# State-space steps: rows swapped and copied to PSUM a step earlier, and a Q projection split around the last step's products

**Profiler page.** The page is one execution under the profiler, slowest core; times in us unless marked ns, Lnnn a source line. Parts: engine busy times, 40 slices in busy tenths (PEclk is TensorE's granted clock), DMA queues, the critical chain, the costliest instruction groups (busy, mean ns, idle before and its releaser), DMA issues.

```text
span 254.6 us, 5102 instructions; the slowest of 8 cores (241.8 to 254.6 us)
## 1 busy us (share of the span) xinstructions
PE 197.9 (78%) x1972; PEld 102.2 (40%) x1972; DVE 206.3 (81%) x347; ACT 160.6 (63%) x241; POOL 165.4 (65%) x256
## 2 busy tenths in 40 slices
PE   0102036666798997899999999699999999999881
PEld 0001004544653465454544755245444444544440
DVE  5899998999847777757699789979997767989873
ACT  2795726955950377947647595599245888777530
POOL 3668988649709888606867877479785585754400
PEclk9999999887999888688888888857888888888899
DMA  5997895000019920400745056700000000010021
GB/s 106 271 333 250 254 284 215 3 5 3 5 33 273 278 104 12 154 3 0 182 147 167 0 166 86 163 1 3 0 0 3 0 1 0 0 44 0 0 80 44
DMA packets 7654, 23.38 MB, mean 92 GB/s; under 512 B 1600, under 2 KB 1728, under 8 KB 6464
## 3 DMA queue, kind: packets, MB, share of 16 engines
q1 hardware_dynamic: 7632, 23.08, 31.3%
HBM read 19.67 MB, written 1.05 MB: 81 GB/s over the span
## 4 chain that ended last, share of the span: by engine, by line
PE 58%; DVE 13%; ACT 9%; issue 8%; POOL 8%; DMA 2%; SPq 0%; POOLq 0%; DVEq 0%; ACTq 0%
PE ps L929 17%; PE ps L1794 10%; PE ps L1064 4%; PE ps L1005 3%; PE ps L1085 3%; PE ps L1782 3%; PE ps L961 3%; PE ps L437 3%; DMA mats<-c_mats 2%; PE ps L1069 2%; PE ps L1019 2%; PE ps L993 2%; ACT w L454 2%; DVE w L686 2%; DVE ps L683 1%
## 5 line engine op out<-in xcount | busy, mean ns | idle before, releaser
L929 PE MATMUL ps<-wi,xT 128*128 128x512 f32 x80 | 44.3, 704 | 0.7 <-ACT xT L1129 0.7
L1794 PE MATMUL ps<-w,wi 128*128 128x512 f16 x128 | 34.6, 436 | 0.0
L169 ACT ACTIVATE slot<-slot,w_inv 128x2048 f32<-128x2048 f32 x12 | 23.6, 2002 | 9.3 <-DVE w_inv L165 9.3
L1737 POOL TENSOR_TENSOR f_u3b<-f_vb,wi 128x512 f32<-128x512 f32 x15 | 19.3, 1287 | 11.6 <-DVE f_vb L1916 6.9
L929 PEld LDWEIGHTS ps<-wi,xT 128*128 128x128 f32 x80 | 16.9, 224 | 18.7 <-issue 17.5
L1794 PEld LDWEIGHTS ps<-w,wi 128*128 128x128 f16 x128 | 13.7, 109 | 19.3 <-issue 18.4
L408 PE MATMUL ps<-va,mats 128*128 128x256 f32 x16 | 6.9, 540 | 16.6 <-DVE va L654 16.6
L1294 DVE TENSOR_REDUCE mneg<-ps 128x4 f16<-128x1024 f32 x16 | 19.0, 1214 | 0.8 <-PE ps L1019 0.8
L437 PE MATMUL ps<-w 128*32 128x32 f32 x512 | 12.0, 214 | 9.5 <-POOL first_of_third L581 4.6
L1170 ACT ACTIVATE PT<-ps 128x1024 f32<-128x1024 f32 x16 | 15.5, 1024 | 2.6 <-PE ps L1085 2.6
L437 PEld LDWEIGHTS ps<-w 128*32 128x32 f32 x512 | 10.9, 125 | 14.1 <-issue 13.3
(11 more groups left out here) (259 smaller groups left out, 565.1 us busy)
## 6 DMA issues: line engine op xcount, KB each, us to landing
slot<-L_ffn_w SPq DMA_DIRECT2D x12, 1024.0 KB, 7.4
wi<-L_attn_W_in SPq DMA_DIRECT2D x4, 768.0 KB, 10.1
f_re<-w SPq DMA_DIRECT2D x4, 288.0 KB, 3.2
f_im<-w SPq DMA_DIRECT2D x4, 288.0 KB, 3.5
wo<-L_attn_W_out SPq DMA_DIRECT2D x1, 1024.0 KB, 6.3
wi<-L_ffn_g SPq DMA_DIRECT2D x1, 1024.0 KB, 10.1
out<-X SPq DMA_DIRECT2D x4, 256.0 KB, 2.0
small<-s4d_c SPq DMA_DIRECT2D x1, 512.0 KB, 5.1
```

Source lines behind the costliest of these rows:

```text
L169: act.activation(self.piece(i), self.piece(i), ACT.Tanh, scale=self.inv[:, w:w + 1]).then_inc(self.squashed, 1)
L929: ins = pe.matmul(ps[:, bank, :], xT[:, k, tok], wi[:, k, cols], start=(k == 0), stop=(k == KD - 1))
L1737: pool.tensor_tensor(u3[:, cols], v[:, cols], g3[:, cols], ALU.mult).then_inc(K["f_u3"], 1)
L1794: ins = pe.matmul(ps[:, 2 * i + j % 2, :], qT[:, t, i, k, :], wT[:, k, 512 * j:512 * j + 512], start=(k == 0), stop=(k == KD - 1))
```

**Starting point.**

- time, median of 2 runs: 257.37 us (257.34 to 257.4)
- time of the profiled execution: 256.38 us
- span of its slowest core (of 241.8 to 254.6): 254.6 us
- busy: PE, DVE, ACT, POOL: 197.9, 206.3, 160.6, 165.4 us
- shares of the chain that ended last: PE, DVE, ACT, issue, POOL, DMA: 58%, 13%, 9%, 8%, 8%, 2%
- one `r1` operation of a step on DVE (L679): 0.95 us
- one `t1` or `t2` operation of a step on POOL (L579, L581): 1.55 us

**Task.**

```python
h = s4d(x, log_dt, log_w_real, w_imag)            # 2 Re( sum_n Cm[n] * exp(dtA[n] * l) ), l = 0..511
h = layernorm(h + attention(layernorm(h)))        # Q, K, V = Xn @ W_in; rotary; softmax; @ W_out
h = layernorm(h + ffn(h))                         # ternary weights: round(tanh(w / mean|w|))

def _L0_tok_ref(C, log_dt, log_w_real, w_imag, L):
    dt = jnp.exp(log_dt)
    Cc = C[..., 0] + 1j * C[..., 1]
    w = -jnp.exp(log_w_real) + 1j * w_imag
    dtA = w * dt[:, None]
    K = dtA[:, :, None] * jnp.arange(L)
    Cm = Cc * (jnp.exp(dtA) - 1.0) / w
    return 2 * jnp.einsum('chn,hnl->chl', Cm, jnp.exp(K)).real
```

**Change tried.** The rows of step k + 2, no longer of step k + 1, are swapped by PE ahead of the products of step k. PE's wait before such a swap is the same expression, but it now names DVE's L683 of step k itself, which reads the bank that is overwritten. ACT copies the plain rows of step k + 2 in step k as well, behind its other copies; in step 0 behind the sum of absolute weights, in step 1 behind four copies of coefficients. ACT's third Tanh over a quarter of the weights (`weights.squash`, L169, 2 us each) goes from step 6 to step 7, behind ACT's copies there. Two of the four k parts of the first tile's Q projection stay ahead of step 7's products, and two come behind them.

```diff
-    def project(self, pe, q):
-        if q == 0:
+    def project(self, pe, q, ks=range(KD)):
+        if q == 0 and ks[0] == 0:
             pe.wait_ge(self.attn.loaded, 16 * KD)
             pe.wait_ge(self.out, 1)
-        for k in range(KD):
+        for k in ks:
             ins = pe.matmul(self.ps[:, self.PROJECTED_IN[q], :], self.xT[:, k, 0:P], self.attn.wi[:, k, q * D:(q + 1) * D],
                             start=(k == 0), stop=(k == KD - 1))
-        ins.then_inc(self.projected, 1)
+        if ks[-1] == KD - 1:
+            ins.then_inc(self.projected, 1)
...
-            if 1 <= k < STEPS - 1:
-                moves += rows_swapped(k + 1)
+            if k < STEPS - 2:
+                moves += rows_swapped(k + 2)
             before_step[k] = (first, len(moves))
...
                 if k == 5:
                     first_tile.transpose(pe)
-                if k == 6:
-                    first_tile.project(pe, 0)
+                if k >= STEPS - 2:
+                    first_tile.project(pe, 0, ((0, 1), (2, 3))[k - (STEPS - 2)])
...
+            def rows_ahead(k):
+                if k < STEPS - 2:
+                    rows_to_psum(k + 2)
...
                 if k == 0:
                     moved(coefs_out[0], coefs_out[0] + 1)
-                if 1 <= k < STEPS - 1:
-                    if k > 1:
-                        moved(*before_step[k])
-                    rows_to_psum(k + 1)
+                if k > 1:
+                    moved(*before_step[k])
                 if k == 1:
                     quadruple()
+                if k:
+                    rows_ahead(k)
                 for i in {0: (0,), 1: (1,), 2: (2, 3)}.get(k, ()):
                     weights.sum_abs(act, 0, i)
+                if k == 0:
+                    rows_ahead(k)
                 if k == 6:
                     first_tile.to_sbuf(act)
-                for i in {4: (0,), 5: (1,), 6: (2,), 7: (3,)}.get(k, ()):
+                for i in {4: (0,), 5: (1,), 7: (2, 3)}.get(k, ()):
                     weights.squash(act, 0, i)
```

**Outcome.** Run time went down by 4.7%.

| | before | changed |
|---|---|---|
| time, median | 257.21 us (255.42 to 258.35) | 245.22 us (244.27 to 249.82) |
| ratio, 95% interval | | 0.9529, 0.9507 to 0.9551 |
| profiled execution, span of its slowest core | 256.38, 254.6 us | 245.13, 243.3 us |
| busy PE, DVE, ACT, POOL on that core | 197.9, 206.3, 160.6, 165.4 us | 176.6, 207.0, 159.9, 165.2 us |
| spans of the eight cores | 241.8 to 254.6 us | 239.2 to 243.3 us |

The kernel became 12 us faster. The ratio compares undisturbed executions, but the kernel before had no undisturbed ones in this measurement, as the next rows show, so its disturbance is in the ratio.

The account below looks back on a forecast made before the run. DVE was taken to bound the eight state-space steps, PE most of what follows. 1.2 us from the waits and 1.0 from the split made 2.2 by the second tile's transpose, 1.8 at the end: 255.6 us, range 254.2 to 257.4.

Parts of the forecast that it names:

- two waits of DVE: DVE waits for ACT's row copies, 1.11 us ahead of step 2 and 0.61 us ahead of step 6; both should go.
- a wait of PE: PE's 1.0 us wait for the second tile, to be taken away by splitting the Q projection around step 7's products.
- PE bounds most of what follows: After the second tile's transpose PE was expected to set the pace, so 1.8 of 2.2 us would reach the end.
- DVE's wait ahead of step 2: Removing this 1.1 us wait should carry to the end of the steps, since DVE stays full behind it.
- The rival that was named: ACT waits for swaps behind DVE; Tanh and copies for steps 5 and 6 late, 2 us lost, about 259 us.

**Why the prediction was wrong.**

**What was predicted.** 255.6 us, from 257.37, within 254.2 to 257.4: the end of two waits of DVE (1.1 us and a little) and of a wait of PE (1.0 us) by the time of the second tile's transpose, 2.2 us in sum, of which 1.8 would reach the end. Measured were 245.22 us against 257.21.

**The main cause.** The kernel before ran with six of its eight cores at a granted clock of 0.81 from 72 to 84 us of the span on, and the changed kernel, where it was profiled, kept its clock. The number that shows it is inside one execution of the kernel before: core 3, which kept its clock, took 241.8 us; core 1, which lost it, took 254.6 us. In the changed kernel all spans are 239.2 to 243.3 us; in three others of its twelve executions one pair of cores had a mean clock of 0.87 to 0.89, and those took 249.0 to 249.8 us. On later occasions the kernel before, unaltered, took 244.0 to 247.4 us whenever every core had a mean clock over 0.90, and 252.4 us and more otherwise; all ten of its times in the first measurement, 255.4 to 258.4 us, are of the second kind. At full clock the change was worth 0.5% in the mean of four occasions (ratios 0.9922 to 0.9991), about 1.2 us; the other 11 us or so are the clock.

**The step that failed** is the starting point, and with it "PE bounds most of what follows". The 257.37 us were taken as the kernel's own time, and the sum priced the moved work alone. That PE bounded what followed was itself a result of the clock: from 172 to 230 us core 1 had PE busy 57.7 of 58 us, core 3 50.5. PE made up 58% of the chain that ended last there, and 17% in an execution of the same kernel with every core near full clock. The profile held the warning. The page's clock line read 8 from a third of the span on, and the list of cores had 241.8 us at 0.969 beside 254.6 us at 0.856. A range that stops at 254.2 us says that the clock stays where it was, for which there was no argument. The likeliest value could have stood as it was; the range, and the chance of over 2% faster (0.02), had to make room for about 243 us.

**The gain of the moved work** was near in size, about 1.2 us at full clock where 1.8 was predicted, and different in its steps:

- The earlier rows ended DVE's wait ahead of step 2, as predicted, and step 2 started 1.53 us earlier in the median of the eight cores. That this carries to the end of the steps was wrong: step 4 started 0.31 us earlier, and step 6's products ended 0.23 us earlier (0.1 to 0.6 us on later occasions), where 1.2 was predicted.
- Most of it was lost in the first operation of the coefficients on DVE, between steps 3 and 4. It reads two tiles in SBUF and took 1.73 us and more on seven of the eight cores, not 0.96, beside POOL's 1.56 us multiplication, which reads two as well. Before, DVE mostly came to it when POOL was nearly through. The Trainium skill, page "SBUF — State Buffer", section "SBUF: two separate sides", calls the port pair of the two engines "an exclusive lock, not a bandwidth split". The trace agrees: the long operation ended 0.80 us after POOL's. So it did on every one of the 48 cores of six traces with the earlier rows: DVE's operation took 0.97 to 2.28 us, the longer the earlier within POOL's it had started, and always ended 0.80 to 0.83 us after the POOL multiplication that ran when it began. Where POOL's next multiplication started while DVE's operation ran (7 of the 48), it took 2.27 to 2.29 us and not 1.55. No run took POOL's operation away altogether.
- The rival that was named, ACT waiting for a swap that waits for DVE in the same step, came true in part. ACT's Tanh of step 4 started 2.56 us later (core 2 of the changed kernel against core 3 before), and its copies for step 6 ended 0.15 to 0.60 us after DVE was ready on seven of eight cores. It cost some of the gain, not the 2 us loss that was feared.
- The split of the Q projection ended PE's wait of 1.05 us on all eight cores, as predicted, and was priced a little high. From the start of the Q projection to the second tile's transpose PE needed 9.6 us before, and a median of 8.8 to 9.1 us in the five traces of the changed kernel: 0.5 to 0.8 us less, where 1.0 was predicted. Step 7's products had 1.91 us of the projection ahead of them and not 3.63, 1.7 us less where 1.8 was predicted, but they took 1.45 to 2.06 us on six cores of the changed kernel, and 1.24 us before, when they ran in one piece. With the split alone the kernel had a ratio of 0.9983 (0.9966 to 1.0), with the earlier rows alone 0.9968 (0.9946 to 0.9989).
- By the second tile's transpose 0.65 us remained in the median of the predicted 2.2 (0.7 to 1.0 us on later occasions). The 1.2 us at the end of the kernel is a little more than that; where the rest arises was not followed.

**What stays open.** Whether the change itself keeps the clock up. With the first measurement left out, the changed kernel had a pair of cores under a mean clock of 0.90 in 3 of 37 executions, where 7.9 would be expected at the shares of the kernel before beside it. In the first measurement it was 3 of 12, against what seems to be all of the kernel before. That points to an effect of the change, but the shares differ as much between occasions, each on another chip, and a difference of the occasion could explain the first measurement. With the Q projection issued twice, 7.1 us without a break, cores fell in 2 of 5 executions against 5 of 11 without it, so a long block there isn't shown to be the trigger.

**What to carry to other kernels.**

Before pricing a change, look at the span and the granted clock of every core. Where cores of one execution differ by 12 us with the clock, the time given is that of the reduced clock, and a change of 1 us can be measured as 12. Repeat the kernel before beside the change on several occasions, and compare executions at the same clock, before any mechanism is made up for a large difference. Compare medians of all cores too, as two single cores can differ by more than the change is worth. And when an operation is moved earlier, ask for each one behind it which engine works at that moment on the same memory: time saved ahead of such an operation can be lost inside it.

**What the runs showed of the hardware.**

- The granted clock has a level of 0.81 besides 1.00 (2.4 GHz) and 0.50 (1.2 GHz; core 7 of the changed kernel had it from 69 to 71 us). The Trainium skill, page "TensorE: Matmul & The Clock Gate", Part 1, describes a peak-current limiter at 13/16 of the clock, which takes "the whole die" there. The level agrees: 13/16 is 0.8125, and the rows have 0.81. The extent does not: cores 2 and 3 stayed at full clock while 0 and 1 of their die were at 0.81, and in all 33 recorded executions with a fall it was pairs of cores. The measurement decides.
- The two cores of a pair fell together, within 0.3 us by each one's own time. On core 4 the level began and ended in these stretches:

```profile
72.00:73.00 1.00, 1.00 (x81) 0.93 (x69) 0.26 (x1) 0.50 (x2) 0.00 (x0) 0.85 0.08 16
73.00:74.00 1.00, 1.00 (x3) 0.43 (x2) 1.00 (x2) 0.00 (x0) 0.00 (x0) 0.81 0.13 21
230.00:231.00 1.00, 1.00 (x5) 0.42 (x4) 0.93 (x5) 0.52 (x1) 0.00 (x0) 0.85 0.00 0
231.00:232.00 1.00, 1.00 (x7) 0.46 (x5) 0.93 (x4) 1.00 (x1) 0.00 (x0) 1.00 0.00 0
```

From 72.2 to 230.8 us that is 159 us, and PE was busy all through these four stretches; on core 1 it is 83.8 to 243.2, also 159 us, and on core 6 82.4 to 242.0, 160 us. This is the only trace with a fall. It can't have been so long everywhere: the fallen cores of other executions had mean clocks of 0.82 to 0.89, where these six had 0.85 to 0.87. A fall cost an execution 7 to 14 us of the kernel before and 4 to 15 us of the changed one.
